# Cross-attention scheduled by four head pairs at a time instead of eight, with the loops over batches written out

### What is the reference?

```python
# x: (8, 64, 256), ctx: (8, 1601, 256); 16 heads of 16
def cross_attention(x, mem, W_kv, W_q, W_proj, b_proj):
    kv = (mem @ W_kv).reshape(B, Nkv, 2, HEADS, HEAD_DIM)
    k, v = kv[:, :, 0].transpose(0, 2, 1, 3), kv[:, :, 1].transpose(0, 2, 1, 3)
    q = (x @ W_q).reshape(B, Nq, HEADS, HEAD_DIM).transpose(0, 2, 1, 3)
    attn = softmax(einsum('bhqd,bhkd->bhqk', q, k) * HEAD_DIM ** -0.5)
    out = einsum('bhqk,bhkd->bhqd', attn, v).transpose(0, 2, 1, 3).reshape(B, Nq, C)
    return out @ W_proj + b_proj

x = x + cross_attention(layernorm(x), ctx, ...)     # where the change acts
x = x + sigmoid_attention(layernorm(x), ...)        # the tail, left as it is
x = x + gated_ffn_attention(layernorm(x), ...)      # the tail, left as it is
```

### What does the change do?

A batch now has two halves of 13 steps, each with one group of four head pairs over all 13 key tiles. In half mh, the keys of group mh of the next batch are projected in steps 0 to 3, the values (7 or 6 of the 13 tiles) in steps 4 to 10, and the 16 maxima of the group that comes next are made in steps 3 to 9; M stands at step 10, T at 11. M, T and the closing step E (normalising the output) now run once a half, on four head pairs, instead of once a batch on eight. The last three P of a half are issued in the first three steps of the next one. The preparation makes 16 maxima instead of 32 and projects keys for batch 0 only; the last batch makes the 16 maxima of its own second group. VectorE takes 6 of the 26 low halves in each batch but the last, GpSimd 20 (before: 10 and 16); the split of the last batch (18 and 8) stays. The hardware loops of all engines are written out. The diff, without the removed schedule, which is shown above, and without hunks that only renumber semaphores:

```diff
 LAG = 3
-AHEAD = 4
 K_AT = [0, 1, 2, 3]
-AHEAD_AT = [23, 24, 25, 25]
-A_AT = [6 + k // 2 for k in range(32)]
-V_AT = [(3, 3), (4, 4), (5, 5), (5, 5), (6, 6)] + [(k, k + 1) for k in range(7, 23, 2)]
-Q_AT, M_AT, T_AT = 2, 22, 24
-CTX_AT = [6, 6, 12, 18]
-DVE_LO = [0, 1, 3, 4, 5, 11, 17, 23, 24, 25]
+V_AT = [[4, 5, 6, 7, 8, 9, 10], [4, 5, 6, 7, 8, 10]]
+A_AT = [3, 4, 4, 5, 5, 5, 6, 6, 7, 7, 7, 8, 8, 9, 9, 9]
+Q_AT, M_AT, T_AT, E_AT = 11, 10, 11, 2
+CTX_AT = [8, 12, 17, 21]
+DVE_LO = [2, 6, 10, 15, 19, 24]
 LAST_LO = [i for i in range(26) if i % 3 != 1 or i > 22]
-V_FIRST = 6
+V_SPLIT = 7
+def projections(mh):
+    at = [(i, ("K", mh, c)) for c, i in enumerate(K_AT)]
+    at += [(i, ("V", V_SPLIT * mh + k)) for k, i in enumerate(V_AT[mh])]
+    return sorted(at, key=lambda a: a[0])
+def schedule(before=True, prepare=True, last=False):
+    steps, late = [], []
+    for mh in range(2):
+        db = mh
+        for i in range(13):
+            new = [s for at, s in projections(mh) if at == i] if prepare else []
+            units = [u for u, at in enumerate(A_AT) if at == i] if not (last and mh) else []
+            steps.append(("S", 0, mh, i))
+            if i:
+                steps.append(("R", 0, mh, i - 1))
+            elif mh or before:
+                steps.append(("R", mh - 1, 1 - mh, 12))
+            if prepare and i == Q_AT:
+                steps.append(("Q", 1, mh))
+            steps += late
+            for s in new:
+                steps.append((s[0], 1) + s[1:])
+            late = [("D", 1) + s for s in new]
+            steps += [("A", db, 1 - mh, u) for u in units[:1]]
+            if i >= LAG:
+                steps.append(("P", 0, mh, i - LAG))
+            elif mh or before:
+                steps.append(("P", mh - 1, 1 - mh, i + 13 - LAG))
+            steps += [("A", db, 1 - mh, u) for u in units[1:]]
+            if i == E_AT and (mh or before):
+                steps.append(("E", mh - 1, 1 - mh))
+            if not (last and mh):
+                steps += [("M", db, 1 - mh)] if i == M_AT else []
+                steps += [("T", db, 1 - mh)] if i == T_AT else []
+    steps += late
+    if last:
+        steps.append(("R", 0, 1, 12))
+        steps += [("P", 0, 1, i) for i in range(13 - LAG, 13)] + [("E", 0, 1)]
+    return steps
+def preparation():
+    steps, late = [("G", 1, 0), ("G", 1, 1)], []
     def project(s):
...
+        out = [(s[0], 1) + s[1:]] + late
+        late[:] = [("D", 1) + s]
         return out
...
+    for c in range(4):
+        steps += project(("K", 0, c))
+    for c in range(4):
+        steps += project(("K", 1, c))
+    steps += [("Q", 1, 0), ("Q", 1, 1)]
+    for k in range(3):
+        steps += project(("V", k))
+    for u in range(16):
+        steps.append(("A", 1, 0, u))
+        if u % 8 not in (0, 4, 7):
+            steps += project(("V", 3 + u - (u // 8 * 3 + (u % 8 > 0) + (u % 8 > 4))))
+    return steps + late + [("M", 1, 0), ("T", 1, 0)]
...
-    UNITS = 4 * HP
+    UNITS = 2 * HP
...
-        steady, first = schedule(), preparation()
-        before_last, last_phase = schedule(ahead=False), schedule(prepare=False, ahead=False)
+        first, batch0, steady = preparation(), schedule(before=False), schedule()
+        last_batch = schedule(prepare=False, last=True)
         def walk(engine, step):
-            def run(steps, b, n, j):
+            def run(steps, b, j):
                 for s in steps:
-                    ahead = s[-1] is True
-                    step(s[:4] if s[0] == "D" else s[:3], b, n + 1 if ahead else n, j, j if ahead else 1 - j)
-            run(first, -1, 0, 1)
-            with engine.Fori(0, 3) as t:
-                for j in range(2):
-                    run(steady, 2 * t + j, 2 * t + j + 1, j)
-            run(before_last, 6, 7, 0)
-            run(last_phase, 7, None, 1)
-        pj_order = [q[:3] for q in first if q[0] in ("K", "V") and q[-1] is not True]
-        assert pj_order == [q[:3] for late in (True, False) for q in steady if q[0] in ("K", "V") and
-                            (q[-1] is True) == late]
-        def pj_of(s, n, nb):
-            idx = pj_order.index(s)
-            return PJ_USES * n + idx, pjb[(PJ_USES * nb + idx) % 2]
+                    n = b + s[1] if s[1] else b
+                    step(s[:1] + s[2:], n, (j + s[1]) % 2)
+            run(first, -1, 1)
+            run(batch0, 0, 0)
+            for t in range(3):
+                for jj in range(2):
+                    run(steady, 2 * t + jj + 1, 1 - jj)
+            run(last_batch, 7, 1)
...
-            with sp.Fori(0, 3) as t:
+            for t in range(3):
...
+                    mh = s[1]
+                    act.wait_ge(mt_ready, 2 * n + mh + 1)
+                    act.activation(Qcur[j][96:98, 4 * mh:4 * mh + 4, :, :].rearrange("p g h q -> p (g h q)"),
+                                   ab2[96:98, 0, :], ACT.Copy).then_inc(m_rows, 1)
                 elif s[0] == "E":
...
+                    h = 2 * n + s[1]
+                    dve.wait_ge(a_free, UNITS * (h + 1) + 2)
                     dve.tensor_reduce(mneg[:, :], m2[:, :, :], AX.X, ALU.max, negate=True).then_inc(mm_step, 1)
-                    dve.wait_ge(mm_step, 2 * n + 1)
+                    dve.wait_ge(mm_step, 2 * h + 1)
                     dve.tensor_scalar(mm[:, :, 0], mneg[:, :], 1.0 / MS, None, ALU.mult).then_inc(mm_step, 1)
-                    dve.wait_ge(mm_step, 2 * n + 2)
+                    dve.wait_ge(mm_step, 2 * h + 2)
                     dve.scalar_tensor_tensor(out=mm[:, :, 1], in0=mneg[:, :], scalar=1.0 / MS, in1=mm[:, :, 0],
                                              op0=ALU.mult, op1=ALU.subtract).then_inc(mm_ready, 1)
                 elif s[0] == "E":
...
-                    i = s[1]
-                    kt, kn = i // 2, knum(i // 2)
+                    mh, i = s[1:]
+                    at = 13 * mh + i
+                    kn = knum(i)
                     if i == 0:
-                        pe.wait_ge(m_rows, b + 1)
+                        pe.wait_ge(m_rows, 2 * n + mh + 1)
                         pe.wait_ge(ms_ready, 32)
-                    pe.wait_ge(exp_done, HALVES * b + i + 1)
+                    pe.wait_ge(exp_done, HALVES * n + at + 1)
                     for q in range(4):
-                        g = 4 * (i % 2) + q
-                        last = pe.matmul(bank[i % 2][0:kn, 128 * q:128 * q + 128],
-                                         Ks[j][0:98, g, 128 * kt:128 * kt + kn],
+                        g = 4 * mh + q
+                        last = pe.matmul(bank[at % 2][0:kn, 128 * q:128 * q + 128],
+                                         Ks[j][0:98, g, 128 * i:128 * i + kn],
                                          Qcur[j][0:98, g, :, :].rearrange("p h q -> p (h q)"),
                                          start=True, stop=True)
...
-                    for g in range(HP):
-                        last = pe.matmul(ab2[96:98, g // 4, 128 * (g % 4):128 * (g % 4) + 128], mm[:, g, :],
-                                         ident16[:, :], start=(g % 4 == 0), stop=(g % 4 == 3),
+                    for q in range(4):
+                        last = pe.matmul(ab2[96:98, 0, 128 * q:128 * q + 128], mm[:, q, :],
+                                         ident16[:, :], start=(q == 0), stop=(q == 3),
                                          skip_group_check=True)
```

More of the change, by code:

```diff
@@ L9 @@
 LAG = 3
-AHEAD = 4
 K_AT = [0, 1, 2, 3]
-AHEAD_AT = [23, 24, 25, 25]
-A_AT = [6 + k // 2 for k in range(32)]
-V_AT = [(3, 3), (4, 4), (5, 5), (5, 5), (6, 6)] + [(k, k + 1) for k in range(7, 23, 2)]
-Q_AT, M_AT, T_AT = 2, 22, 24
-CTX_AT = [6, 6, 12, 18]
-DVE_LO = [0, 1, 3, 4, 5, 11, 17, 23, 24, 25]
-LAST_LO = [i for i in range(26) if i % 3 != 1 or i > 22]
-V_FIRST = 6
[L23 to L54, removed]
-            steps += late
[L56 to L71, removed]
@@ L72, in schedule @@
     return steps
 def preparation():
[L78 to L90, removed]
+    steps, late = [("G", 1, 0), ("G", 1, 1)], []
+    def project(s):
+        out = [(s[0], 1) + s[1:]] + late
+        late[:] = [("D", 1) + s]
+        return out
+    for c in range(4):
[5 more added lines that the diff above has]
+        steps += project(("V", k))
@@ L102, in perceiver_layer @@
     HALVES = 2 * KT
+    assert KT == 13
     EDGE = [0, 401, 801, 1201, 1601]
@@ L155, in perceiver_layer @@
         x_sb = sb("x_rows", [128, NT, D])
[L156 to L161, removed]
+        m2 = sb("unit_max", [128, 4, 4])
+        mneg = sb("neg_max", [128, 4])
+        mm = sb("neg_max_hilo", [128, 4, 2], f16)
+        rsum = sb("rsum", [128, 4])
+        vlo_part = sb("vlo_part", [128, 4, 32])
+        osum = sb("osum", [128, 4, DH])
         stats = sb("stats", [128, 2 * NT, 6])
@@ L315, in perceiver_layer, with pj_index, pj_of @@
         dve_step = sem("dve_step")
-        steady, first = schedule(), preparation()
```

(140 more changed lines are left out.)

58 lines of the change are left out of this document (20 added, 38 removed).

### What does the profiler show before the change?

One profiled execution on the slowest core, in us unless ns is written; L12 is line 12 of the kernel. 1 busy time (PEld: TensorE's weight loads), 2 busy tenths in 40 slices (PEclk: granted clock), 3 DMA queues, 4 the chain that ended last, 5 costly groups with the idle time before them and its releaser, 6 DMA issues.

```text
span 458.7 us, 11749 instructions
## 1 busy us (share of the span) xinstructions
PE 381.7 (83%) x4178; PEld 279.9 (61%) x4178; DVE 340.6 (74%) x707; ACT 222.0 (48%) x434; POOL 201.7 (44%) x184
## 2 busy tenths in 40 slices
PE   1887869999996999999699999999978659553696
PEld 1344448767763777677367768767757545352575
DVE  3448959988984898899459979988987653637364
ACT  2342266577563666755365676567667500110131
POOL 1490236816940694487048736813745430100100
PEclk9998999999997999999889999999997877888599
DMA  8486944055234403541542156006100000000001
GB/s 312 142 206 173 374 114 109 3 172 137 55 145 110 105 7 144 125 94 30 178 97 61 48 168 146 3 19 154 46 1 4 1 0 0 0 2 0 1 1 46
DMA packets 15161, 40.54 MB, mean 88 GB/s; under 512 B 3780, under 2 KB 5444, under 8 KB 15108
## 3 DMA queue, kind: packets, MB, share of 16 engines
q1 hardware_dynamic: 14456, 38.78, 30.0%
q0 software_dynamic: 384, 0.79, 0.7%
q10 hardware_dynamic: 272, 0.26, 0.2%
HBM read 18.04 MB, written 0.52 MB: 40 GB/s over the span
## 4 chain that ended last, share of the span: by engine, by line
PE 47%; DVE 29%; issue 15%; ACT 5%; POOL 2%; DMA 1%; DVEq 1%; ACTq 0%; POOLq 0%
PE pj L960 18%; DVE unit_max L667 14%; PE max_banks L974 5%; PE bank L899 5%; PE acc_banks L921 4%; DVE v_stack L661 3%; PE bank L1010 2%; ACT probs L506 2%; DVE k_lo L656 2%; PE pj L1010 2%; PE acc_banks L924 2%; PE max_banks L1010 2%; DVE neg_max_hilo L674 2%; PE acc_banks L1010 2%; PE bank L931 1%
## 5 line engine op out<-in xcount | busy, mean ns | idle before, releaser
L355 POOL TENSOR_TENSOR probs_lo<-probs 128x512 f16<-128x512 f32 x120 | 132.6, 1110 | 138.8 <-ACT probs L506 136.5
L506 ACT ACTIVATE probs<-bank 128x512 f32<-128x512 f32 (+1 forms) x208 | 123.4, 597 | 73.2 <-PE bank L899 71.9
L667 DVE TENSOR_REDUCE unit_max<-max_banks 128x1 f32<-128x401 f32 x256 | 133.6, 566 | 6.0 <-PE max_banks L974 5.8
L974 PE MATMUL max_banks<-k_stack,q_stack 96*128 96x401 f16 x256 | 86.8, 341 | 10.0 <-DVE unit_max L667 7.9
L899 PE MATMUL bank<-q_stack,k_stack 98*128 98x128 f16 (+1 forms) x832 | 83.0, 224 | 9.8 <-issue 8.1
L355 DVE TENSOR_TENSOR probs_lo<-probs 128x512 f16<-128x512 f32 (+1 forms) x88 | 72.5, 834 | 23.6 <-ACT probs L506 23.6
L921 PE MATMUL acc_banks<-v_stack,probs 128*128 128x65 f16 (+1 forms) x832 | 73.4, 192 | 4.4 <-DVE probs_lo L355 2.9
L899 PEld LDWEIGHTS bank<-q_stack,k_stack 98*128 98x128 f16 (+1 forms) x832 | 60.5, 100 | 20.5 <-issue 11.6
L924 PE MATMUL acc_banks<-v_stack,probs_lo 128*128 128x33 f16 (+1 forms) x832 | 70.3, 179 | 0.0
L921 PEld LDWEIGHTS acc_banks<-v_stack,probs 128*128 128x128 bf16 (+1 forms) x832 | 61.7, 98 | 9.7 <-DVE probs_lo L355 2.8
L960 PE MATMUL pj<-w_kv_hi,ctx 128*128 128x256 f16 (+1 forms) x208 | 57.8, 278 | 4.2 <-DVE k_lo L656 3.2
(11 more groups left out here) (204 smaller groups left out, 424.4 us busy)
## 6 DMA issues: line engine op xcount, KB each, us to landing
ctx<-ctxT SPq DMA_DIRECT2D x8, 1601.0 KB, 6.8
k_stack<-k_hi SPq DMA_DIRECT2D x128, 100.1 KB, 2.2
k_stack<-k_lo SPq DMA_DIRECT2D x64, 100.1 KB, 2.2
w_attn_sb<-w_attn SPq DMA_DIRECT2D x1, 1024.0 KB, 7.9
w_ffn_sb<-w_ffn SPq DMA_DIRECT2D x1, 1024.0 KB, 9.9
vectors<-vecs SPq DMA_DIRECT2D x1, 896.0 KB, 5.4
q_stack_all<-k_stack SPq DMA_DIRECT2D x12, 64.0 KB, 2.4
q_stack_all<-k_stack POOLq DMA_DIRECT2D x12, 64.0 KB, 2.5
```

Of the source, the lines that this page charges most:

```text
L355: eng.tensor_tensor(out=Plo[0:kn, g, :], in0=P32[0:kn, g, :], in1=P32[0:kn, g, :].bitcast(bf16)[:, 1::2], op=ALU.subtract).then_inc(done, 1)
L506: act.activation(P32[0:kn, g, :], bank[i % 2][0:kn, :], ACT.Exp, bias=EXP_SHIFT, scale=EXP_SCALE).then_inc(exp_done, 1)
L667: dve.tensor_reduce(m2[:, u // 4, u % 4:u % 4 + 1], ab2[:, u % 2, 0:UW], AX.X, ALU.max)\
L974: pe.matmul(ab2[:, u % 2, 0:UW], Qcur[nb][0:96, g, :, :].rearrange("p h q -> p (h q)"), Ks[nb][0:96, g, a:a + UW], start=True, stop=True). ...
```

### How long did it take before?

| | |
|---|---|
| median of 3 runs | 460.38 us (459.3 to 461.06) |
| profiled execution | 460.55 us, span 458.7 us |
| busy in the span | PE 381.7 us (83%), DVE 340.6 (74%), ACT 222.0 (48%), POOL 201.7 (44%) |
| 256 maxima (unit_max, DVE) | 133.6 us busy, 566 ns each |
| low halves of the exponentials | POOL 120 at 1110 ns, DVE 88 at 834 ns |
| chain that ended last | PE 47%, DVE 29%, issue 15%, ACT 5% |
| preparation | up to about 60 us |
| batches 0 to 7 | about 60 to 363 us; the last one, which prepares nothing, 338 to 363 |
| tail | about 363 to 458.7 us |

### Faster or slower?

Slower: a run takes 9.7% more time than it did.

The changed kernel takes 506.67 us (median of 4 runs, 502.72 to 508.0) against 460.72 us of the kernel before beside it: a ratio of 1.097 (95% interval 1.089 to 1.106). It is slower by 46 us; the forecast was 440 us.

A forecast was written before the change was run, and what follows sets the result against it. The prediction took VectorE and TensorE together as the bound: 460.4 us, minus 13 for loops, minus 11 for preparation, plus 3 for the last batch, gives 439.4, said as 440 us, between 428 and 454.

The forecast's parts named there:

- The preparation: Before the first batch: maxima taking 22.2 us; half the units and no keys ahead were to save 11 us.
- the last batch: Final batch, 25 us before: 16 added maxima, about 9 us of VectorE, 6 fitting in idle time; about 3 us lost.
- the steady batch: Batch inside the loop without a back edge: predicted to stay near 38.7 us.
- the loops: Hardware loop's back edges, 6.5 us more per batch holding one; writing the loops out was to give 13 us.
- E was counted as 1.5 us of VectorE busy time: Steady batch: M and E coming twice add about 1.5 us on VectorE, against 3.3 us saved by four low halves.
- The hand-over: Maxima of four head pairs passing M, T and ScalarE's copy within three short steps, twice a batch; counted as cancelling the drain.
- the drain at the end of a batch: End of each batch before: was to go away, its gain counted as cancelling the cost of the tighter hand-overs.
- The way it would end slower: Halves wait for M and T, or maxima beside values fill VectorE: 2.2 us a half, 31 us, about 471 us; slower 0.08.

### Why was the prediction wrong?

**The main cause.** The kernel became 46 us slower (506.67 against 460.72) because the steady batch grew from 38.7 to 46.6 - 47.8 us while VectorE and TensorE got no more work. The new schedule sets VectorE's work in the wrong steps, in two ways, and an edit of one list or number undoes each. Packing the 16 maxima of a half into the value steps cost 34 us (starting five of them instead of one in steps 0 to 3, beside the keys: 472.8 us). Putting E, the closing step that normalises the output, between the key steps cost 37 us (moved from step 2 to step 11: 469.9 us). With both undone the same schedule by four head pairs took 444.1 us, 4% under the kernel before, and its batch 37.9 us. The 62.6 us that the two edits give back are more than the whole loss, as the gains of the loops and the preparation had been hidden under it. Most of those 4% are the loops: the kernel before with nothing but its loops written out took 447.6 us.

**Where it failed: the steady batch.** The prediction kept it near 38.7 us, from sums: VectorE gives up four low halves and gets M, which joins the maxima, and E twice, TensorE keeps its matmuls. The sums were about right: in one batch VectorE was busy 34.96 us, against 34.6 in one of the kernel before with its loops written out. But a batch is a row of stretches with different limits, and their lengths add. In the kernel before, in its form with the loops written out, the maxima took 20.4 us, in which VectorE was busy 20.3, and in the other 18.3 us, with TensorE busy 17.5 of them, VectorE was busy 14.3. After, the maxima stretches held three more value tiles and two low halves of keys (VectorE busy 22.3 us) and took 24.6 us; in the remaining 22.1 us VectorE was busy only 12.7. The four low halves given to GpSimd all came from outside the maxima stretch, where VectorE had room (eight stood there before, four now; two stand among the maxima in either kernel), so by this count they shortened nothing; no run gave them back. The prediction said itself that maxima limit one part and projections the other, and then did not cut the new schedule into those parts. Such a cut points the right way but is not the whole: the larger busy time of the two engines in each stretch adds up to 39.6 us after and 37.8 before, 1.8 of the 7.9 us. The rest is waiting inside the stretches, 4.2 us of it behind E.

**E was counted as 1.5 us of VectorE busy time; its place is what costs.** Each engine works in its own order. E (1.65 us, from 126.75 to 128.40 in the chain) came ahead of k_lo, the instruction that frees a PSUM bank for the next projection, so TensorE waited 1.4 us in every first half with E amid its keys. In six of the seven second halves it waited 2.8 us, since a low half behind E took 2.02 us instead of 0.68: it ran beside a GpSimd instruction that also reads SBUF. And the granted clock of TensorE, 1.00 before that wait (2.4 GHz), was 0.70 on average in 131 to 134 us, just behind it, so part of that stretch ran at the lower level, 1.2 GHz; three batches on, behind the same wait, it was 0.50, all of it at the lower level. The two stretches by engine (us, PE, PEld, DVE, ACT, POOL, PEclk, DMA share, GB/s):

```profile
131.00:134.00 3.00, 3.00 (x27) 2.33 (x27) 2.18 (x5) 0.99 (x2) 0.85 (x2) 0.70 0.28 64
```

```profile
273.00:276.00 3.00, 2.96 (x22) 2.17 (x23) 1.98 (x4) 0.42 (x2) 0.39 (x1) 0.50 0.17 40
```

In the first of them six matmuls of a value tile took 1.28 us of the chain in place of 0.66. With only the GpSimd piece moved two steps later the low half took 0.68 us, second halves 22.0 us at a granted clock of 1.00, and the kernel 489.2 us: 17.5 of the 37 us. Of these the longer wait is 8.1 us (1.35 us six times), so by this estimate the lower clock behind it costs about as much again. E itself ran beside GpSimd too: its last instruction, attn_out, took 0.93 us each time it stood amid the keys, beside a GpSimd low half, and 0.29 us, for twice the head pairs, in the kernel before. That may be about half of each wait of 1.4 us; no run tested it.

**The loops: right.** The prediction gave 13 us for two back edges. Written out alone in the kernel before, they gave 16.0 us on the median (447.6 against 463.6 in the same series; the kernel before had taken 460.7 us beside the changed kernel), and 12.6 us in the trace between the first and the last hand-over of maxima. Its seven batches then take 266.7 us, the changed kernel's 328.1: in these seven batches the loss of the new schedule alone is 61 us, and the loops' gain is hidden in it.

**The preparation: right mechanism, too large.** 11 us were expected from half the maxima; it ended 7.2 us earlier. The first maximum began no earlier than before (36.42 us against 36.45), as TensorE stood still for 4.07 us ahead of it with nothing to wait for that the profile shows. The kernels with written-out loops all have such a stop there, of 2.1 to 4.1 us, and the kernel before has none; its cause stays open. Behind it the granted clock was 0.60 until 41 us (1.00 from 41 to 53 us), and ten value projections stand between the 16 maxima, so TensorE set part of the pace.

**The last batch, which now makes 16 maxima: 3 us expected, 7.0 us measured.** They were packed into seven steps as well, with VectorE busy 12.25 of the 13 us from 386 to 399 us. By this about 2 of the 9 us of added maxima fitted in its idle time, not 6.

**The hand-over was counted as cancelling against the drain at the end of a batch.** Dropping all of it after the preparation (the maxima no longer joined, transposed and copied) gave 16 us (490.5 us), in a kernel that has two a batch where the one before has one. Before its scores TensorE waited 6.5 us in all for ScalarE's copy, against 1.2 us before. So it did not cancel in full, but 16 us at the most are no main cause. How much the drain had cost was not measured by itself.

**The way it would end slower** was named in part: maxima and values filling VectorE while TensorE idles, or waits at every hand-over, at 2.2 us a half. E ahead of k_lo, and its overlap with GpSimd, were not named. The size was too small: against a batch of 38.7 us the loss was 7.9 to 9.1 us, or 3.9 to 4.6 us a half. It was given a chance of 0.08.

### What carries over to other kernels?

When a schedule is rearranged, sum the work of each engine for each stretch of steps, take the larger one in each, and add those; the sums over a period hide where an engine is full. The result is a lower bound (39.6 us here, for a batch that took 46.6), and the waits come on top. A short piece of work on an engine that is on average idle is dear where it stands ahead of the instruction that frees the busiest engine's buffer: look in the chain for what stands just before such a release. Before giving work of one engine to another, see in which stretch it runs; what stands where the engine has room is not what limits it.

### What did the runs show of the hardware that was not expected?

- A VectorE tensor_tensor of 128x512 with two SBUF inputs took 2.02 us when it began 0.04 us after a GpSimd tensor_tensor of 1.52 us (128.28 to 129.80 us), and 0.68 us alone. It ended at 130.34, 0.54 us after GpSimd's. The Trainium skill (SBUF — State Buffer, SBUF: two separate sides) says that a VectorE instruction with two SBUF inputs and a GpSimd one that reads SBUF exclude each other at a shared port pair, and that whichever starts first has it for the whole instruction; the trace agrees (0.54 us from GpSimd's end, near the 0.68 us of the instruction alone). The same shows on a small instruction: attn_out, 128x64 with two SBUF inputs, took 0.93 us while GpSimd made a low half beside it (105.19 to 106.23 us; attn_out ended at 106.31). In the kernel with E at step 11 it took 0.23 us where GpSimd was idle (at 93.36 us) and 1.24 us where a GpSimd instruction of 1.52 us had begun 0.36 us before it (at 114.02 us); no projection waited there.
- In the changed kernel all six waits of 2.8 us on TensorE were followed by a lower granted clock, 0.65 to 0.81 over the next 9 us, and all waits of 1.4 us by 1.00. The wait alone does not decide it: with the maxima spread TensorE had six waits of 2.65 us at the same place, and the clock of the 9 us behind them was 0.81, 1.00, 0.81, 1.00, 0.81, 1.00. Its batches alternate with it, between 43.4 and 41.8 us.
- A back edge of the hardware loop cost 6.3 us in the trace (12.6 us for two). TensorE stood still for 3.17 us at the first and 3.54 us at the second with nothing to wait for that the profile shows, and behind that the granted clock was 0.63 (142 to 150 us) and 0.66 (226 to 236 us). Over the stretches that hold a back edge it was 0.91 to 0.93, in the others 1.00.
